# Moving the last gates and projections of a two-layer graph network into other places of the tail

## The chip, the cores and the metric

The kernel runs on one core of one Trainium2 chip. The metric is the device time of one execution in microseconds (us); the time of a kernel is the median of several executions.

## The reference, cut to what matters

There are 2048 nodes with 256 features each and a dense 2048 x 2048 adjacency that is mostly zeros. The first layer normalizes the adjacency's rows and adds the result to x, with a layer norm behind it. The change lies in the second layer, which is:

```python
def _L1_gnn_ref(x, adj_a, adj_b, W_sa, a_sa, W_gcnb, b_gcnb, Wa, ba, Wb, bb):
    type_sum_a = adj_a @ x
    type_sum_b = adj_b @ x
    attn_a = jax.nn.sigmoid(jnp.concatenate([type_sum_a, x], axis=1) @ Wa.T + ba)
    attn_b = jax.nn.sigmoid(jnp.concatenate([type_sum_b, x], axis=1) @ Wb.T + bb)
    h = x @ W_sa
    s_left = h @ a_sa[0, :Hd]
    s_right = h @ a_sa[0, Hd:]
    scores = s_left[:, None] + s_right[None, :]
    e = jnp.where(adj_a != 0, jnp.exp(-jax.nn.leaky_relu(scores, 0.01)), 0.0)
    attn = e / (jnp.sum(e, axis=1, keepdims=True) + 1e-05)
    x_a = attn @ h
    x_b = adj_b @ (x @ W_gcnb) + b_gcnb
    return jax.nn.sigmoid(attn_a * x_a + attn_b * x_b)
...
x = _layernorm(x + _L0_gnn_ref(x, adj), axis=-1)
x = _layernorm(x + _L1_gnn_ref(x, adj, adj, ...), axis=-1)
```

Both adjacencies of the second layer are the same matrix, so `adj @ x` is made once. It serves for the gates `attn_a` and `attn_b` and, multiplied by `W_gcnb`, for `x_b`.

## The kernel before, in words

**Tiling.** The nodes are 16 blocks of 128 rows. The second layer goes through them in 4 groups (`NG`) of 4 blocks (`GB`), and for each group through the 16 tiles of neighbours in 8 pairs (`PG`); a pair has a running number `m` from 0 to 31 (`NP` = 32). Every product is made of three matmuls of parts (high by high, low by high, high by low), by `three` at L940 to L943.

**What one group makes.** `agg_pair(m)` adds a pair's share of `adj @ x` to the PSUM tile `agg`. `exp_pair(m)` adds a pair's share of `e @ h` to `e_acc`, one PSUM bank for each of the four blocks; an additional column of ones in `h` gives the row sums of `e`. ScalarE and VectorE make the operands ahead of it: `exps`, `mask`, `exp_hi` and `exp_lo` for `e`, and `agg_to_hi` and `agg_to_lo` split the finished `agg` into `agg_hi` and `agg_lo`. `project_g(b)` multiplies block b of `agg` by the gate weights and `W_gcnb`, six matmuls into bank b % 2 of `g_out`. It waits for `agg_lo`, and by `nbp_done` for the neighbour step of the block that used the bank before it.

**Gates of two blocks.** `gated_neighbours(i)` on VectorE serves blocks 2i and 2i + 1. `logits(i)` adds the gate columns of `g_out` to those of the nodes, and waits for both projections. ScalarE makes a Tanh of it (`gates`), and VectorE makes the sigmoid of that (`attention`). ScalarE then scales the bias by the gate, once for each block (`gated_bias`), and VectorE makes `nb_part` = gate times `g_out` plus gated bias (`neighbours`, once for each block).

**Output of a batch.** A batch is a whole group for the first three groups and a single block for each of blocks 12 to 15 (batches 3 to 6). `combine` makes row sum, its inverse and the factor, each a short instruction on VectorE, and then `z` from `e_acc` and `nb_part`. ScalarE makes a Tanh (`final`). `sigmoid_sum` adds the residual, `moments` makes the statistics (`stats2`, `mv2`), GpSimd makes `rstd2` from the variance, and `finish` on VectorE scales the block. SyncE stores it, in the order of the batches.

**Order in the tail.** Each engine's order is written out by hand and each engine works it off in order; a wait holds everything behind it on that engine. For the last four pairs (`TAIL` = 4, `m` from 28 to 31) TensorE does not go through all four blocks for each pair, but makes four passes, one for each block r: pairs 28 to 31 for block 12, then for block 13, and so on. At the end of each pass `e_used` releases `combine` for that block. The projections of blocks 12 and 13 stand inside pair 30 of pass 0, those of 14 and 15 inside pair 30 of pass 1. VectorE makes the gates of blocks 12 and 13 (`gated_neighbours(6)`) ahead of the output of block 12, and those of 14 and 15 (`gated_neighbours(7)`) in one piece behind the `moments` of block 12. ScalarE has the same order in either kernel: Tanh of block 12, gates and two biases of blocks 14 and 15, Tanh of blocks 13, 14 and 15.

Of the kernel before, what the change touches and what calls it, by code (L numbers as in the profile page):

```python
# [7 lines left out]
def two_layer_gnn(nc, x, adj, adj_t, adj_t01, w_cat, wt_sa, a_cols, bias_row, out):  # L8
# [4 lines left out]
    NB = N // P  # L13
# [25 lines left out]
    NG = N // GN  # L39
    GB = GN // P  # L40
    PG = NB // 2
    NP = NG * PG
# [3 lines left out]
    TAIL = 4  # L46

    ctx = ExitStack()
    with ctx:
# [140 lines left out]
        def once(eng, s, value):  # L190
            if value > 0:
                eng.wait_ge(s, value)
# [21 lines left out]
        batches = [(g * GB, GB) for g in range(NG - 1)] + [(NB - GB + i, 1) for i in range(GB)]  # L214
# [393 lines left out]
        def _(dve):  # L608
# [182 lines left out]
            def logits(i):  # L791
                dve.wait_ge(g_done, 2 * i + 2)
                once(dve, tl_done, i)
                nc.vector.tensor_tensor(zl[:, :, :], g_out[:, :, D:D + 2], nodecols[:, 2 * i:2 * i + 2, GATES],
                                        ALU.add).then_inc(zl_done, 1)

            def attention(i):
                g = i // 2
                dve.wait_ge(tl_done, i + 1)
                nc.vector.tensor_scalar(attn[:, g % 2, 2 * (i % 2):2 * (i % 2) + 2, :], tl[:, :, :], 0.5, 0.5,  # L800
                                        ALU.mult, ALU.add).then_inc(attn_done, 1)

            def neighbours(b):
                dve.wait_ge(gb_done, b + 1)
                once(dve, z_done, GB * (b // GB))
                nc.vector.scalar_tensor_tensor(out=nb_part[:, b % GB, :], in0=g_out[:, b % 2, 0:D],
                                               scalar=attn[:, b // GB % 2, b % GB, 1:2], in1=gated_b[:, b % 2, :],
                                               op0=ALU.mult, op1=ALU.add).then_inc(nbp_done, 1)

            def gated_neighbours(i):  # L810
                logits(i)
                attention(i)
                neighbours(2 * i)
                neighbours(2 * i + 1)

            def combine(i):
                b, n = batches[i]
                g, s = b // GB, slice(b % GB, b % GB + n)
                if n == GB:
                    dve.wait_ge(e_used, PG * (g + 1))  # L820
                else:
                    dve.wait_ge(e_used, NP - TAIL + 1 + b % GB)
                once(dve, recip_done, i)
                if i == 0:
                    dve.wait_ge(qleft_done, 1)
                nc.vector.scalar_tensor_tensor(out=rrow[:, s], in0=q_left[:, b:b + n], scalar=SUM_EPS,
                                               in1=e_acc[:, s, D:D + 1].rearrange("p b o -> p (b o)"), op0=ALU.mult,
                                               op1=ALU.add).then_inc(row_done, 1)
                dve.wait_ge(row_done, i + 1)
                once(dve, coef_done, i)  # L830
                nc.vector.reciprocal(recip[:, s], rrow[:, s]).then_inc(recip_done, 1)
                dve.wait_ge(recip_done, i + 1)
                once(dve, z_done, b)
                nc.vector.tensor_tensor(coef[:, s], recip[:, s], attn[:, g % 2, s, 0:1].rearrange("p b o -> p (b o)"),
                                        ALU.mult).then_inc(coef_done, 1)
                dve.wait_ge(coef_done, i + 1)
                once(dve, out_stored, 16 * min(i, NG - 1))
                for r in range(b % GB, b % GB + n):
                    dve.wait_ge(nbp_done, g * GB + r + 1)
                    nc.vector.scalar_tensor_tensor(out=z[:, r, :], in0=e_acc[:, r, 0:D], scalar=coef[:, r:r + 1],  # L840
                                                   in1=nb_part[:, r, :], op0=ALU.mult, op1=ALU.add).then_inc(z_done, 1)

            def sigmoid_sum(i):

                b, n = batches[i]
                t = z[:, b % GB:b % GB + n, :]
                dve.wait_ge(th_done, i + 1)
                nc.vector.scalar_tensor_tensor(out=t, in0=t, scalar=0.5, in1=x1[:, b:b + n, :],
                                               op0=ALU.mult, op1=ALU.add).then_inc(y2_done, 1)

            def moments(i):
                b, n = batches[i]
                dve.wait_ge(y2_done, i + 1)
                for r in range(b % GB, b % GB + n):
                    nc.vector.bn_stats(stats2[:, r, :], z[:, r, :]).then_inc(st2_done, 1)
                for r in range(b % GB, b % GB + n):
                    dve.wait_ge(st2_done, b // GB * GB + r + 1)
                    nc.vector.bn_aggr(mv2[:, r, :], stats2[:, r, :]).then_inc(mv2_done, 1)

            def finish(i):  # L860
                b, n = batches[i]
                dve.wait_ge(rstd2_done, i + 1)
                for r in range(b % GB, b % GB + n):
                    nc.vector.tensor_scalar(z[:, r, :], z[:, r, :], mv2[:, r, 0:1], rstd2[:, r:r + 1], ALU.subtract,
                                            ALU.mult).then_inc(out_done, 1)
# [26 lines left out]
            for m in range(NP):  # L892
# [20 lines left out]
                    agg_to_lo(g)  # L913
                if kp in (6, 7) and m < NP - 1:
                    gated_neighbours(2 * g + kp - 6)
            n = len(batches)
            for i in range(NG - 1, n):
                combine(i)
                if i > NG - 1:
                    finish(i - 1)  # L920
                sigmoid_sum(i)
                moments(i)
                if i == NG - 1:
                    gated_neighbours(NB // 2 - 1)
            finish(n - 1)

        @block.tensor
        def _(pe):
# [11 lines left out]
            def three(dst, hi, lo, mv_hi, mv_lo, start, stop):  # L940
                nc.tensor.matmul(dst, hi, mv_hi, start=start, stop=False)  # L941
                nc.tensor.matmul(dst, hi, mv_lo, start=False, stop=False)  # L942
                return nc.tensor.matmul(dst, lo, mv_hi, start=False, stop=stop)  # L943
# [117 lines left out]
            def exp_blocks(m, j, r):  # L1061
                t = 2 * (m % PG) + j
                rs = slice(r * P, (r + 1) * P)
                return three(e_acc[:, r, 0:EC], e_hi[m % RING][:, j, rs], e_lo[m % RING][:, j, rs], h_hi[:, t, :], h_lo[:, t, :],
                             t == 0, t == NB - 1)

            def exp_ready(m):
                pe.wait_ge(elo_done, m + 1)
                if m // PG == 0:
                    pe.wait_ge(hlo_done, 2 * (m % PG) + 2)  # L1070
                if m == 0:
                    pe.wait_ge(h_pad, 3)
                    pe.wait_ge(lo_done, ALL_PARTS)
                    pe.wait_ge(y_done, NB)
# [11 lines left out]
            def project_g(b):  # L1086
                g = b // GB
                pe.wait_ge(agglo_done, KT * (g + 1))
                if b == 0:
                    pe.wait_ge(xtlo_done, NB)  # L1090
                if b == 1:
                    pe.wait_ge(hlo_done, NB)
                once(pe, nbp_done, b - 1)
                rs = slice((b % GB) * P, (b % GB + 1) * P)
                for k in range(KT):
                    last = three(g_out[:, b % 2, 0:GC], agg_hi[:, k, rs], agg_lo[:, k, rs], w_hi[:, k, HC:WC],
                                 w_lo[:, k, HC:WC], k == 0, k == KT - 1)
                last.then_inc(g_done, 1)
# [20 lines left out]
            for r in range(GB):  # L1119
                for m in range(NP - TAIL, NP):  # L1120
                    if r == 0:
                        exp_ready(m)
                    for j in range(2):
                        last = exp_blocks(m, j, r)
                        if r < 2 and m == NP - 2:
                            project_g(NB - GB + 2 * r + j)
                last.then_inc(e_used, 1)


# [39 lines left out]
```

## Time and profile before

| what | before |
|---|---|
| median of 3 executions (lowest, highest) | 350.80 us (350.71, 351.02) |
| profiled execution, whole | 350.48 us |
| its span, first to last instruction | 348.7 us |
| TensorE busy (matmuls) | 337.7 us, 97% |
| VectorE busy | 274.5 us, 79% |
| ScalarE busy | 264.4 us, 76% |
| GpSimd busy | 58.7 us, 17% |
| granted TensorE clock, mean | 0.995 |

Matmuls are pipelined: one of a block takes 0.28 us from start to its modelled end, and the next starts 0.12 us behind it, so times between starts tell how long a stretch of TensorE takes. Times in the rows are counted from the span's start. In the timeline "x2" is two instructions merged, whose time runs from the start of the first to the end of the last. A tile's name tells the operation: `zl` is written by the logits, `tl` by the Tanh of the gates, `attn` by the attention gates, `gated_b` by the gated bias, `rrow` by the row sum.

### The profile page before, as it was taken

The page shows a single profiled execution, that of the slowest core. Times are in us where ns is not written, and L with a number is a line of the kernel's source. Part 1 is how long each engine was busy: PE and PEld are TensorE (multiplying, and loading weights), DVE is VectorE, ACT ScalarE, POOL GpSimd, SP SyncE. Part 2 cuts the span into 40 slices and gives each one's busy share as a digit, 9 for nine tenths or more (in the row PEclk, how much of TensorE's full clock was granted, in tenths as well). Part 3 has the DMA queues.
Part 4 walks back from the last instruction along what each step waited for, and adds up shares of the span by engine and source line. Part 5 has one row for each costly group of instructions (what it writes and reads, how often), then busy time and mean ns, then how long its engine had stood idle before and what let it go on. Part 6 is the DMA issues. An engine that isn't in the chain of part 4 may idle for free.

```text
span 348.7 us, 6502 instructions
## 1 busy us (share of the span) xinstructions
PE 337.7 (97%) x2460; PEld 320.3 (92%) x2460; DVE 274.5 (79%) x478; ACT 264.4 (76%) x364; POOL 58.7 (17%) x113
## 2 busy tenths in 40 slices
PE   8998999999999999999999999999999999999991
PEld 7898999999999999988989889999989899898991
DVE  3678988888888888776886778977579977688775
ACT  4768678888888883779998879988868997597630
POOL 1326232222322222220000002000003000020002
PEclk9999999999999999999999999999999999999997
DMA  7965333353375102312436761532303622111001
GB/s 231 373 241 227 121 122 123 121 160 125 127 121 180 78 1 105 139 60 84 158 20 194 75 137 62 180 123 75 107 0 113 190 90 93 63 61 60 2 9 51
DMA packets 13662, 40.14 MB, mean 115 GB/s; under 512 B 3392, under 2 KB 5568, under 8 KB 11968
## 3 DMA queue, kind: packets, MB, share of 16 engines
q1 hardware_dynamic: 13632, 39.74, 37.0%
q8 instruction: 19, 0.31, 0.4%
q14 instruction: 11, 0.09, 0.1%
HBM read 37.63 MB, written 2.11 MB: 114 GB/s over the span
## 4 chain that ended last, share of the span: by engine, by line
PE 69%; DVE 10%; DMA 8%; ACT 7%; issue 4%; POOL 1%; SPq 1%; POOLq 0%; ACTq 0%; DVEq 0%
PE e_acc L941 12%; PE e_acc L943 12%; PE e_acc L942 12%; PE agg L943 5%; PE agg L941 5%; PE agg L942 5%; PE agg L937 3%; PE e_acc L937 3%; DMA sl_scratch<-nodecols 3%; DVE e_lo L782 3%; PE g_out L941 2%; PE e_acc L992 2%; DMA sl_rows<-sl_scratch 2%; PE g_out L943 2%; PE g_out L942 2%
## 5 line engine op out<-in xcount | busy, mean ns | idle before, releaser
L943 PE MATMUL e_acc<-h_hi,e_lo 128*128 128x258 f32 x256 | 72.3, 282 | 0.0
L942 PE MATMUL e_acc<-h_lo,e_hi 128*128 128x258 f32 x256 | 72.2, 282 | 0.0
L941 PE MATMUL e_acc<-h_hi,e_hi 128*128 128x258 f32 x256 | 72.2, 282 | 0.0
L941 PE MATMUL e_acc<-x_hi,blk_hi 128*128 128x256 f32 x224 | 64.2, 286 | 0.0
L943 PE MATMUL e_acc<-x_hi,blk_lo 128*128 128x256 f32 x224 | 63.0, 281 | 0.0
L942 PE MATMUL e_acc<-x_lo,blk_hi 128*128 128x256 f32 x224 | 62.8, 280 | 0.0
L782 DVE TENSOR_TENSOR e_lo<-e,e_hi 128x1024 fp32r<-128x1024 f32 x32 | 39.2, 1224 | 19.8 <-ACT e_hi L523 19.6
L941 PE MATMUL agg<-ct_hi,x_hi 128*128 128x512 f32 x128 | 50.4, 393 | 0.0
L943 PE MATMUL agg<-ct_hi,x_lo 128*128 128x512 f32 x128 | 50.2, 392 | 0.0
L942 PE MATMUL agg<-ct_lo,x_hi 128*128 128x512 f32 x128 | 50.1, 391 | 0.0
L942 PEld LDWEIGHTS e_acc<-h_lo,e_hi 128*128 128x128 f32 x256 | 48.4, 189 | 1.1
L941 PEld LDWEIGHTS e_acc<-h_hi,e_hi 128*128 128x128 f32 x256 | 48.3, 189 | 1.1
L943 PEld LDWEIGHTS e_acc<-h_hi,e_lo 128*128 128x128 f32 x256 | 48.4, 189 | 0.0
L501 ACT ACTIVATE e<-sl_rows,nodecols 128x512 f32<-128x512 f32 x64 | 42.7, 716 | 3.7 <-DVE e_lo L782 3.6
L513 ACT ACTIVATE e<-e,nodecols 128x512 f32<-128x512 f32 x64 | 42.7, 716 | 0.0
L943 PEld LDWEIGHTS e_acc<-x_hi,blk_lo 128*128 128x128 f32 x224 | 42.3, 189 | 0.0
L942 PEld LDWEIGHTS e_acc<-x_lo,blk_hi 128*128 128x128 f32 x224 | 42.3, 189 | 0.0
L941 PEld LDWEIGHTS e_acc<-x_hi,blk_hi 128*128 128x128 f32 x224 | 42.1, 188 | 0.0
L772 DVE TENSOR_TENSOR ct_lo<-c,ct_hi 128x1024 fp32r<-128x1024 f32 x32 | 38.8, 1215 | 4.0 <-ACT ct_hi L490 3.7
L777 DVE SCALAR_TENSOR_TENSOR e<-c,e 128x1024 f32<-128x1024 f32 x32 | 39.1, 1223 | 1.5 <-ACT e L513 1.2
L621 DVE SCALAR_TENSOR_TENSOR inc<-pos,scale,rows 128x1024 f32<-128x1024 int8 x28 | 35.8, 1277 | 1.6 <-POOL scale L338 1.6
L490 ACT CAST ct_hi<-c 128x1024 fp32r<-128x1024 f32 x32 | 33.2, 1041 | 1.7 <-DMA c<-adj_t 1.6
(125 smaller groups left out, 655.0 us busy)
## 6 DMA issues: line engine op xcount, KB each, us to landing
c<-adj_t SPq DMA_DIRECT2D x32, 512.0 KB, 3.4
rows<-adj SPq DMA_DIRECT2D x13, 1024.0 KB, 4.8
x<-x SPq DMA_DIRECT2D x3, 512.0 KB, 6.2
rows<-adj_t SPq DMA_DIRECT2D x3, 512.0 KB, 5.6
out<-z SPq DMA_DIRECT2D x3, 512.0 KB, 3.3
rows<-adj SPq DMA_DIRECT2D x2, 512.0 KB, 5.7
sl_rows<-sl_scratch SPq DMA_DIRECT2D x4, 256.0 KB, 5.1
w_f<-w_cat SPq DMA_DIRECT2D x1, 520.0 KB, 6.6
```

What stands on the lines that cost most here:

```text
L490: nc.scalar.copy(flat(ct_hi[m % RING]), flat(c[m % 4])).then_inc(cthi_done, 1)
L501: nc.scalar.activation(e[m % 2][:, j, :], sl_rows[:, g * GN:(g + 1) * GN], ACT.Relu, bias=nodecols[:, 2 * kp + j, RIGHT:RIGHT + 1]).then_i ...
L513: nc.scalar.activation(e[m % 2][:, j, :], e[m % 2][:, j, :], ACT.Exp, scale=SLOPE - 1.0, bias=nodecols[:, t, NEG_RIGHT:NEG_RIGHT + 1]).the ...
L621: nc.vector.scalar_tensor_tensor(out=inc[:, cs], in0=pos[b % 2][:, cs], scalar=scale[:, :], in1=rows[:, b % 3, cs], op0=ALU.mult, op1=ALU. ...
L772: nc.vector.tensor_tensor(flat(ct_lo[m % RING]), flat(c[m % 4]), flat(ct_hi[m % RING]).bitcast(F32), ALU.subtract).then_inc(ctlo_done, 1)
L777: nc.vector.scalar_tensor_tensor(out=flat(e[m % 2]), in0=flat(c[m % 4]), scalar=0.0, in1=flat(e[m % 2]), op0=ALU.not_equal, op1=ALU.mult). ...
L782: nc.vector.tensor_tensor(flat(e_lo[m % RING]), flat(e[m % 2]), flat(e_hi[m % RING]).bitcast(F32), ALU.subtract).then_inc(elo_done, 1)
L937: last = nc.tensor.transpose(turned[i][:, t * P:(t + 1) * P], inc[:, c], ident[:, :])
L941: nc.tensor.matmul(dst, hi, mv_hi, start=start, stop=False)
L942: nc.tensor.matmul(dst, hi, mv_lo, start=False, stop=False)
L943: return nc.tensor.matmul(dst, lo, mv_hi, start=False, stop=stop)
L992: last = nc.tensor.matmul(pos_acc[b] if kind[0] == "p" else acc[b][:, 0:EC], left, (x_hi if kind[1] == "h" else x_lo)[:, t, :], start=t == ...
```

## The change

On TensorE, all four projections of the last group leave the middle of pair 30. Those of blocks 12 and 13 now stand behind pair 29 of pass 0, and those of blocks 14 and 15 behind pair 28 of pass 1. On VectorE, `gated_neighbours(7)` is no longer one piece. Its `logits` stands behind the `combine` of block 12, its `attention` behind the `sigmoid_sum` of block 12, and its two `neighbours` between the `combine` and the `sigmoid_sum` of block 13. The `finish` of block 12 moves from behind the `combine` of block 13 to behind that of block 14, where the `finish` of block 13 stands too. The order on ScalarE, GpSimd and SyncE is not changed, and no instruction is added or removed.

```diff
--- before.py
+++ after.py
@@ -913,16 +913,28 @@
                     agg_to_lo(g)
                 if kp in (6, 7) and m < NP - 1:
                     gated_neighbours(2 * g + kp - 6)
-            n = len(batches)
-            for i in range(NG - 1, n):
-                combine(i)
-                if i > NG - 1:
-                    finish(i - 1)
-                sigmoid_sum(i)
-                moments(i)
-                if i == NG - 1:
-                    gated_neighbours(NB // 2 - 1)
-            finish(n - 1)
+
+            i, last = NG - 1, NB // 2 - 1
+            combine(i)
+            logits(last)
+            sigmoid_sum(i)
+            attention(last)
+            moments(i)
+            combine(i + 1)
+            neighbours(2 * last)
+            neighbours(2 * last + 1)
+            sigmoid_sum(i + 1)
+            moments(i + 1)
+            combine(i + 2)
+            finish(i)
+            finish(i + 1)
+            sigmoid_sum(i + 2)
+            moments(i + 2)
+            combine(i + 3)
+            finish(i + 2)
+            sigmoid_sum(i + 3)
+            moments(i + 3)
+            finish(i + 3)
 
         @block.tensor
         def _(pe):
@@ -1122,8 +1134,9 @@
                         exp_ready(m)
                     for j in range(2):
                         last = exp_blocks(m, j, r)
-                        if r < 2 and m == NP - 2:
-                            project_g(NB - GB + 2 * r + j)
+                    if (r, m) in ((0, NP - 3), (1, NP - TAIL)):
+                        project_g(NB - GB + 2 * r)
+                        project_g(NB - GB + 2 * r + 1)
                 last.then_inc(e_used, 1)
```

## Rows read from the trace of the kernel before

**Rows 1.** busy time, clock by stretch: us, then each engine's busy us, PEclk, DMA share, GB/s
```profile
326.70:341.70 15.00, 14.87 (x122) 14.45 (x120) 11.10 (x33) 5.13 (x12) 1.50 (x4) 1.00 0.03 9
341.70:345.00 3.30, 0.00 (x1) 0.00 (x0) 3.00 (x10) 0.42 (x1) 0.74 (x2) 1.00 0.15 49
```

**Rows 2.** timeline of TensorE in the four passes: start us, us, engine, operation
```profile
328.07 0.29 PE L943 MATMUL e_acc<-h_hi,e_lo 128*128 128x258 f32 x1
...
328.84 0.39 PE L941 MATMUL g_out<-w_hi,agg_hi 128*128 128x258 f32 x1
...
330.63 0.28 PE L943 MATMUL g_out<-w_hi,agg_lo 128*128 128x258 f32 x1
...
331.35 0.28 PE L943 MATMUL e_acc<-h_hi,e_lo 128*128 128x258 f32 x1
...
333.25 0.29 PE L941 MATMUL g_out<-w_hi,agg_hi 128*128 128x258 f32 x1
...
335.66 0.28 PE L943 MATMUL e_acc<-h_hi,e_lo 128*128 128x258 f32 x1
...
338.54 0.28 PE L943 MATMUL e_acc<-h_hi,e_lo 128*128 128x258 f32 x1
...
341.42 0.28 PE L943 MATMUL e_acc<-h_hi,e_lo 128*128 128x258 f32 x1
```

**Rows 3.** the same timeline, weight loads of TensorE
```profile
328.84 0.19 PEld L941 LDWEIGHTS g_out<-w_hi,agg_hi 128*128 128x128 f32 x1 [0.34 <-DVE agg_lo L788]
...
333.14 0.19 PEld L941 LDWEIGHTS g_out<-w_hi,agg_hi 128*128 128x128 f32 x1
```

**Rows 4.** the same timeline, VectorE; in brackets idle time and its releaser
```profile
327.51 1.28 DVE L788 TENSOR_TENSOR agg_lo<-agg,agg_hi 128x512 fp32r<-128x512 f32 x2
328.71 1.22 DVE L782 TENSOR_TENSOR e_lo<-e,e_hi 128x1024 fp32r<-128x1024 f32 x1
330.95 0.16 DVE L794 TENSOR_TENSOR zl<-g_out,nodecols 128x4 f32<-128x4 f32 x1 [1.02 <-PE g_out L943]
331.38 0.17 DVE L800 TENSOR_SCALAR attn<-tl 128x4 f32<-128x4 f32 x1 [0.27 <-ACT tl L536]
332.13 0.89 DVE L806 SCALAR_TENSOR_TENSOR nb_part<-g_out,attn,gated_b 128x256 f32<-128x256 f32 x2 [0.58 <-ACT gated_b L543]
332.93 0.14 DVE L826 SCALAR_TENSOR_TENSOR rrow<-q_left,e_acc 128x1 f32<-128x1 f32 x1
...
333.51 0.48 DVE L840 SCALAR_TENSOR_TENSOR z<-e_acc,coef,nb_part 128x256 f32<-128x256 f32 x1
334.47 0.43 DVE L848 SCALAR_TENSOR_TENSOR z<-z,x 128x256 f32<-128x256 f32 x1 [0.48 <-ACT z L555]
334.93 0.43 DVE L855 BATCH_NORM_STATS2 stats<-z 128x6 f32<-128x256 f32 x1
...
335.50 0.14 DVE L794 TENSOR_TENSOR zl<-g_out,nodecols 128x4 f32<-128x4 f32 x1
...
337.46 0.14 DVE L826 SCALAR_TENSOR_TENSOR rrow<-q_left,e_acc 128x1 f32<-128x1 f32 x1
...
340.02 0.14 DVE L826 SCALAR_TENSOR_TENSOR rrow<-q_left,e_acc 128x1 f32<-128x1 f32 x1
...
342.58 0.14 DVE L826 SCALAR_TENSOR_TENSOR rrow<-q_left,e_acc 128x1 f32<-128x1 f32 x1
```

**Rows 5.** the same timeline, ScalarE and GpSimd
```profile
331.58 0.91 ACT L543 ACTIVATE gated_b<-b_bc,attn 128x256 f32<-128x256 f32 x2 [0.24 <-DVE attn L800]
...
340.47 0.56 POOL L386 TENSOR_TENSOR rstd<-var,minus_half 128x1 f32<-128x1 f32 x1
```

**Rows 6.** timeline of earlier groups: VectorE, a weight load of TensorE, VectorE
```profile
198.06 0.88 DVE L806 SCALAR_TENSOR_TENSOR nb_part<-g_out,attn,gated_b 128x256 f32<-128x256 f32 x2 [0.58 <-ACT gated_b L543]
...
198.66 0.19 PEld L941 LDWEIGHTS g_out<-w_hi,agg_hi 128*128 128x128 f32 x1 [0.51 <-issue]
...
314.43 1.37 DVE L864 TENSOR_SCALAR z<-z,mv,rstd 128x256 f32<-128x256 f32 x4
```

## The prediction

> **What bounds the kernel now.** I began with the busy times by stretch. TensorE works 14.87 of the last 15.00 us of its stream [rows 1], so until about 341.7 us the end can come sooner only if TensorE has less to do or waits less; the change gives it the same 24 block matmuls per pass and the same 24 projection matmuls (six per block). Behind its end lie 7 us in which it does nothing. So I read who decides when those 7 us begin: the TensorE timeline of the four passes and, beside it, VectorE's.
>
> The passes end with the matmuls that start at 331.35, 335.66, 338.54 and 341.42 [rows 2]. Between the last two lie 24 matmuls in 2.88 us, 0.12 each. A consumer on VectorE starts 0.32 after the start of the last matmul that it waits for (330.63 for the projection, 330.95 for the logits) [rows 2, 4], so the blocks are ready for `combine` at 331.67, 335.98, 338.86 and 341.74. `combine` of the four blocks starts with the row sum, at 332.93, 337.46, 340.02 and 342.58 [rows 4]. **VectorE lags TensorE** by 1.26, 1.48, 1.16 and 0.84 us. From the last start, 342.58, everything to the end is one serial chain (combine, Tanh, sum, statistics, rstd, last scaling, store); it takes 6.12 us of the 348.7 and the change leaves it as it is. So the change can win at most the last lag, 0.84 us, less what it does to TensorE's end.
>
> Why VectorE lags: after the statistics of block 12 it makes the gates of blocks 14 and 15 in one piece, from 335.50 to 337.46 [rows 4], 1.96 us, in which it waits for ScalarE twice, as in the chain before (0.27 ahead of 331.38, 0.58 ahead of 332.13). Later blocks take 2.56 us of VectorE each against 2.88 of TensorE, so the lag shrinks by about 0.32 per block and is not gone by the end.
>
> **The change, part by part.**
>
> *Projections of blocks 12 and 13 (pass 0), ahead of pair 30 instead of inside it.* They don't start sooner. They need agg_lo, whose second half ends at 327.51 + 1.28 = 328.79, and the projection's weight load starts at 328.84 after a wait [rows 3, 4]. TensorE now gets there behind pair 29, whose last matmul starts at 328.07, instead of behind the three matmuls of pair 30 that followed it [rows 2]. These (0.36 us) move behind the projections. The wait grows from about 0.3 to about 0.65 us, and all that TensorE does after the projections is **0.36 us later**: the passes end with matmuls at 331.71, 336.02, 338.90 and 341.78, ready for `combine` at 332.03, 336.34, 339.22 and 342.10. Taken away, on the other hand, are the three matmuls between the two projections: block 13's last one starts at 330.27 instead of 330.63. Pair 31's e_lo is done at 328.71 + 1.22 = 329.93 [rows 4], before TensorE comes to it.
>
> The longer idle stretch could cost clock. The rows give 1.00 for the whole of 326.7 to 341.7 with the present wait in it, and still 1.00 in 341.7 to 345, where TensorE does nothing for 3.3 us [rows 1]. I count zero for it.
>
> *Gates of blocks 12 and 13.* Unchanged in order; they start 0.36 sooner with the projection: logits 330.59, neighbour steps 331.77 and 332.17, row sum of block 12 at 332.57 (from 330.95, 332.13 and 332.93 [rows 4]).
>
> *Projections of blocks 14 and 15 (pass 1), behind pair 28.* Six matmuls into the pass: 331.83 + 0.72 = 332.55, and its weight load 0.11 before it (333.14 ahead of 333.25 [rows 2, 3]). **This is the change's one new tight wait**: projection 14 waits for the first neighbour step of block 12, which ends at 331.77 + 0.48 = 332.25. The nearest row for the way back to TensorE is an earlier group, where the step began at 198.06 and the weight load came at 198.66 [rows 6]: 0.60 from start to load, so 332.37, against 332.44 wanted. Slack about 0.06 us. Bounds: nothing if the row holds, below nothing is excluded since TensorE can't be earlier than its own stream, and every 0.1 us that the step is late costs 0.1. I take zero. Projection 15 follows at 333.27 and waits for the second step, ready at 332.77: 0.4 slack. Its last matmul starts at 333.87, so the logits of 14 and 15 can run at 334.19.
>
> *VectorE's new order.* `combine` of block 12 from 332.57; its output step starts 0.58 behind (332.93 to 333.51 [rows 4]), 333.15 to 333.63. Then the logits of the last two blocks **hold VectorE until 334.19**; queued behind them is the sum of block 12, which could have run at 334.11, 0.96 behind the output step as at 333.51 and 334.47 [rows 4]. Cost 0.17, then sum 334.28, attention gates 334.62 (0.43 behind their logits, as 330.95 and 331.38), statistics 334.74 and VectorE free at 335.31 (0.46 behind the sum and 0.57 behind the statistics, as 334.47, 334.93 and 335.50 [rows 4]). Block 13 is not ready until 336.34: **VectorE has caught up, with 1.03 us to spare**, which covers all of that 0.17.
>
> `combine` of 13: 336.34, output step 336.92. In the hole where VectorE waited for its Tanh now go the two neighbour steps, at 337.32 and 337.72 (the pair takes 0.80 to the next instruction, 332.13 to 332.93 [rows 4]). ScalarE has made their two biases by then: 0.20 behind the attention gates and 0.91 long [rows 4, 5], from 334.82 to 335.73. The sum comes at 338.12 instead of 337.88, statistics 338.58, row sum of block 14 possible at 339.15. Block 14 is ready at 339.22: margin 0.07.
>
> `combine` of 14: output step 339.80 to 340.28. Both finishes go into the next hole: 340.20 and 340.52 (four in 1.37 us, 0.41 each, so 0.32 apart [rows 6]). The second needs an rstd from GpSimd: it ended at 340.47 + 0.56 = 341.03, 1.01 behind VectorE's freeing at 340.02 [rows 4, 5], so here by 340.16. Sum 340.84, statistics 341.30, free at 341.87. Block 15 is ready at 342.10: margin 0.23. SyncE's stores of blocks 12 and 13 come later, by about 1.8 us for the first; nothing waits for them but the end, and the last store follows the last scaling as before. GpSimd's order stays.
>
> **Sum.** Last `combine` at 342.10 instead of 342.58: 0.48 us less, which is 0.84 of lag removed less 0.36 of TensorE lost to the longer wait. The profiled execution took 350.48 us, a span of 348.7 and 1.78 around it; it becomes 350.0. It was 0.32 below the median of 350.8, so on the median's level the forecast is **350.3 us**.
>
> **The rivals.**
>
> *VectorE does not fit the steps into the holes.* If an instruction started only when the one before had ended, the neighbour steps would lie at 337.43 and 337.94, the row sum of block 14 at 339.57, the finishes at 340.66 and 341.10, and the last row sum at 342.66: 0.08 later than now, 350.9 us. Against it: four finishes in 1.37 us where end to end they would take 4 x 0.41 = 1.64, and the two neighbour steps in 0.89 instead of 0.96 [rows 4, 6]. The Trainium skill, page "VectorE: DVE Perf Modes", section "The DRAIN you can't avoid", says that the next instruction does not start until the pipe empties, and excepts one that is not held. The trace shows the exception on these very instructions, so its general rule gets a small chance: 0.08. Halfway, with one margin lost (the 0.07 ahead of block 14 or the 0.23 ahead of block 15), it would be about 350.6 us: 0.12.
>
> *TensorE does not lose the 0.36.* If agg_lo comes as much sooner, the last `combine` starts at 341.74 and the gain is the whole lag of 0.84: 350.0 us. For it: only that executions of this kernel differ by 0.3 us; against it: no instruction ahead of agg_lo is moved on VectorE or ScalarE. Chance 0.15. That the projections come sooner, as the change puts it, is half true in any case: the first two gain nothing at their start.
>
> *Slower: TensorE stalls ahead of projection 14.* Place: the wait for the first neighbour step. Point from which it decides: the step 0.06 late starts the stall, and some 0.4 late, with the 0.11 that a restart costs (the matmul at 328.84 took 0.39, others 0.28 [rows 2]), uses up the gain. With the gate chain late by its own length, 1.18 (330.95 to 332.13 [rows 4]), the change would be 1.18 - 0.06 + 0.11 - 0.48 = 0.75 in the red, 351.55 us. Against it: in that chain VectorE and ScalarE have nothing else to do, they wait for one another alone [rows 4, 5]. Chance 0.05.
>
> **How the numbers follow.** Forecast 0.60, larger gain 0.15, half 0.12, no room 0.08, stall 0.05. About 0.2% (0.7 us) is what a measurement of this kernel can tell from no change. Faster by more than that is the larger gain and the edge of the forecast, where runs differ by some 0.15 to either side: 0.15 + 0.03 = 0.18. Slower by more: the stall, 0.05. Within: 0.77. The range takes in the larger gain and, on the other side, no room: 349.9 to 350.9, which leaves out the stall and the edges.
>
> **What would show it.** Right: the first projection still starts at agg_lo's end with a wait of about 0.65 us; pass ends 0.36 later than the four above; no TensorE gap ahead of projection 14; VectorE idle before the row sums of blocks 13, 14 and 15, ended by TensorE; last row sum about 0.5 sooner and the 6.1 us behind it unchanged. Wrong: a TensorE gap in pass 1, row sums that start straight behind the statistics of the block before, or a clock below 1.00 before 341.7.

## The result and the profile after

| | before | changed |
|---|---|---|
| median of 15 executions each, same comparison | 350.59 us | 349.87 us |
| lowest to highest | 350.05 to 351.31 | 348.88 to 350.54 |
| ratio to before, 95% interval | | 0.9978 (0.9971 to 0.9986) |
| profiled execution, span | 350.48, 348.7 us | 350.16, 348.4 us |

By the ratio the changed kernel takes 0.77 us less (0.22%, interval 0.14% to 0.29%); the two medians differ by 0.72. Forecast were 350.3 us in a range from 349.9, so the median lies 0.03 us below the range, and the ratio's interval lies on both sides of the 0.2% that the prediction took as the limit of what can be told. The traces show that the tail did what was forecast. All of the tail hangs on the split of the last `agg`, so I count times from the start of `agg_lo`: 327.51 in the kernel before [rows 4], 327.63 in the changed one.

TensorE's timeline of the changed kernel (start us, us, engine, operation), with the lines that answer to [rows 2]. The bracket holds idle time and its releaser.

```profile
328.19 0.28 PE L955 MATMUL e_acc<-h_hi,e_lo 128*128 128x258 f32 x1
328.97 0.39 PE L953 MATMUL g_out<-w_hi,agg_hi 128*128 128x258 f32 x1 [0.49 <-DVE agg_lo L788]
...
330.40 0.28 PE L955 MATMUL g_out<-w_hi,agg_lo 128*128 128x258 f32 x1
...
331.83 0.28 PE L955 MATMUL e_acc<-h_hi,e_lo 128*128 128x258 f32 x1
...
332.56 0.28 PE L955 MATMUL e_acc<-h_hi,e_lo 128*128 128x258 f32 x1
332.68 0.28 PE L953 MATMUL g_out<-w_hi,agg_hi 128*128 128x258 f32 x1
...
336.14 0.28 PE L955 MATMUL e_acc<-h_hi,e_lo 128*128 128x258 f32 x1
...
339.03 0.28 PE L955 MATMUL e_acc<-h_hi,e_lo 128*128 128x258 f32 x1
...
341.92 0.28 PE L955 MATMUL e_acc<-h_hi,e_lo 128*128 128x258 f32 x1
```

The first projection still starts at agg_lo's end. The matmul ahead of it starts 0.78 earlier (328.19 to 328.97), against 0.41 in the kernel before (from 328.43, three matmuls of 0.12 behind 328.07, to 328.84 [rows 2]). Block 13's last projection matmul starts at 330.40 (forecast 330.27 on the trace of before). The ends of the passes, 331.83, 336.14, 339.03 and 341.92, are the forecast 331.71, 336.02, 338.90 and 341.78 plus the 0.12 us by which agg_lo starts later, to within 0.02. Ahead of projection 14 (332.56 to 332.68) there is no gap.

VectorE's timeline of the changed kernel, in answer to [rows 4]:

```profile
327.63 1.28 DVE L788 TENSOR_TENSOR agg_lo<-agg,agg_hi 128x512 fp32r<-128x512 f32 x2
...
332.70 0.14 DVE L826 SCALAR_TENSOR_TENSOR rrow<-q_left,e_acc 128x1 f32<-128x1 f32 x1
...
334.30 0.16 DVE L794 TENSOR_TENSOR zl<-g_out,nodecols 128x4 f32<-128x4 f32 x1 [0.55 <-PE g_out L955]
...
336.46 0.15 DVE L826 SCALAR_TENSOR_TENSOR rrow<-q_left,e_acc 128x1 f32<-128x1 f32 x1 [0.99 <-PE e_acc L955]
...
337.45 0.87 DVE L806 SCALAR_TENSOR_TENSOR nb_part<-g_out,attn,gated_b 128x256 f32<-128x256 f32 x2
...
339.36 0.16 DVE L826 SCALAR_TENSOR_TENSOR rrow<-q_left,e_acc 128x1 f32<-128x1 f32 x1
...
340.34 0.73 DVE L864 TENSOR_SCALAR z<-z,mv,rstd 128x256 f32<-128x256 f32 x2
...
342.24 0.15 DVE L826 SCALAR_TENSOR_TENSOR rrow<-q_left,e_acc 128x1 f32<-128x1 f32 x1 [0.16 <-PE e_acc L955]
```

The row sum of block 12 comes at 332.70 and the second logits at 334.30, as forecast (332.57 and 334.19, plus 0.12). The neighbour steps (337.45) and the finishes (340.34) lie in pairs in the waits of other blocks. Blocks 13 and 15 wait for TensorE (0.99 and 0.16 us), where before no row sum of the four waited. For block 14 the timeline shows no idle time, but its row sum starts 0.33 behind the last matmul of its pass (339.03 to 339.36), and the chain that ended last (each instruction followed back to what released it) goes through TensorE there. Two pieces of that chain (start, us, what):

```profile
339.19 0.14 PE e_acc L955
339.36 0.17 DVE rrow L826
```

So VectorE has caught up, and the last row sum starts 0.32 behind TensorE's last matmul. From agg_lo it lies at 342.24 - 327.63 = 14.61 us, against 342.58 - 327.51 = 15.07 before: **0.46 us less, where 0.48 was worked out**. What follows the last row sum takes 6.16 us of the span (6.12 before; the spans are given to 0.1 us). The same chain names the store of an output as what released the last output step at 342.82. The program waits there only for the stores of the first three groups, and the step starts 0.20 behind the factor (342.62), as in the kernel before, so no wait for a store is shown.

Clock and busy time of the two stretches, in answer to [rows 1]:

```profile
326.70:341.70 15.00, 14.51 (x121) 14.30 (x120) 11.47 (x34) 5.25 (x12) 1.50 (x4) 1.00 0.00 1
341.70:345.00 3.30, 0.50 (x5) 0.29 (x3) 2.67 (x10) 0.42 (x1) 0.76 (x3) 1.00 0.34 113
```

TensorE is idle for 0.49 us in the first of them instead of 0.13. The granted clock is 1.00 as before, the level of 2.4 GHz.

### The profile page after: what moved, and what is told of

Read it like the earlier page. It is cut to its first block, busy times and chain, and to the rows that moved or that the text cites. A ratio compares the mean times of both kernels' runs of the same rounds, so it can differ in the third digit from the quotient of the medians.

```text
span 348.4 us, 6502 instructions
## 1 busy us (share of the span) xinstructions
PE 337.0 (97%) x2460; PEld 319.2 (92%) x2460; DVE 274.0 (79%) x478; ACT 264.5 (76%) x364; POOL 59.0 (17%) x113
## 4 chain that ended last, share of the span: by engine, by line
PE 79%; DVE 10%; DMA 5%; issue 2%; ACT 1%; POOL 1%; POOLq 0%; SPq 0%; ACTq 0%; DVEq 0%
PE e_acc L953 15%; PE e_acc L955 15%; PE e_acc L954 15%; PE agg L953 7%; PE agg L954 7%; PE agg L955 7%; PE e_acc L949 3%; PE agg L949 3%; DMA rows<-adj_t 3%; PE g_out L953 2%; PE g_out L955 2%; PE g_out L954 2%; DMA rows<-adj 2%; DVE e_lo L782 2%; DVE e L777 1%
## 5 line engine op out<-in xcount | busy, mean ns | idle before, releaser
L523 ACT CAST e_hi<-e 128x1024 fp32r<-128x1024 f32 x32 | 33.2, 1038 | 0.8 <-DVE e L777 0.7
```

The lines of the kernel that those rows point to most:

```text
L523: nc.scalar.copy(flat(e_hi[m % RING]), flat(e[m % 2])).then_inc(ehi_done, 1)
```

## The experiments

The tail gives 0.46 us and the first comparison (the one above) 0.77. The theory T of the runs below is that the tail is all, and the rest is spread between executions. Its rival U is that the change also speeds up something ahead of the tail. Further rivals concern which half of the change pays. Results first; the last two columns are the measured ratio and what the tail alone would give for it (its difference to 15.07 us, divided by 350.6).

| kernel | agg_lo starts | from agg_lo to last row sum, expected | measured | ratio to before, 95% interval | from the tail |
|---|---|---|---|---|---|
| before | 327.51 | | 15.07 | | |
| before_again | 327.66 | | 15.09 | 0.9997 (0.9987 to 1.0008) | 1.0001 |
| changed | 327.63 | 14.59 | 14.61 | 0.9978 (0.9971 to 0.9986) | 0.9987 |
| after_again | 327.23 | 14.61 | 14.60 | 0.9990 (0.9978 to 1.0003) | 0.9987 |
| after_third | 328.10 | 14.6 | 14.62 | 1.0003 (0.9989 to 1.0018) | 0.9987 |
| pe_alone | 328.18 | 14.71 | 14.73 | 0.9982 (0.9969 to 0.9996) | 0.9990 |
| dve_alone | 327.43 | 14.33 or 14.23 | 14.24 | 0.9979 (0.9970 to 0.9989) | 0.9976 |
| first_back | 327.76 | 14.23 | 14.26 | 0.9978 (0.9954 to 1.0002) | 0.9977 |
| later_projections | 328.41 | 13.85 | 13.88 | 0.9955 (0.9939 to 0.9970) | 0.9966 |
| later_again | 328.60 | 13.88 | 13.89 | 0.9973 (0.9960 to 0.9987) | 0.9966 |
| one_pair_earlier | 328.83 | 15.26 | 15.26 | 1.0010 (0.9992 to 1.0028) | 1.0005 |

**The two kernels again** (before_again, after_again, after_third: no edit).

> The kernel before, unchanged, timed against itself. Theory T (the change works in the tail alone: 0.46 us less from agg_lo of the last group to the last row sum, and the rest of the measured 0.77 us is the spread between executions): ratio 1.000, interval of about 0.07% to either side, and the start of agg_lo differs between executions by some tenths of a us. Rival U (the change also makes something ahead of the tail faster by about 0.3 us): the same here; the start of agg_lo lies near 327.5 in every look at this program.

> The changed kernel, unchanged, timed again. T: from agg_lo to the last row sum 14.61 us as in the first look, ratio near 0.9987 (0.46 us), interval towards 1 from the 0.9978 of the first time. U: ratio again 0.9978 (0.77 us), and agg_lo earlier than in the kernel before by about 0.3 us.

> The changed kernel once more, for the size of its gain and the spread ahead of the tail. T: agg_lo to last row sum 14.6 us again, ratio 0.9987, and a start of agg_lo anywhere from 327.2 to 328.9. U: ratio 0.9978 and agg_lo about 0.3 us ahead of the other programs of this job.

The tail of the changed kernel repeats to 0.02 us in three executions, and that of the kernel before in two. The three comparisons of the same changed kernel gave 0.9978, 0.9990 and 1.0003, which is 0.9990 in the mean; 0.9987 lies inside the second interval, 0.0001 above the first and 0.0002 below the third, so one comparison differs from the next by more than the intervals say. Over all nine comparisons of edited kernels the measured ratio lies between 0.0011 below and 0.0016 above what the tail gives, and 0.0001 above it in the mean: a gain of 0.0009 ahead of the tail, as U wants it, is not there on average. The start of agg_lo shows no sign of U that repeats. It is 327.23, 327.63 and 328.10 with the change, 327.51 and 327.66 without it; after_again starts 0.43 ahead of before_again, as U would have it, but the changed kernel of the first comparison 0.12 behind the kernel before, and after_third latest of all five.

**The projections alone** (pe_alone): the kernel before with this edit of TensorE only.

```diff
                     for j in range(2):
                         last = exp_blocks(m, j, r)
-                        if r < 2 and m == NP - 2:
-                            project_g(NB - GB + 2 * r + j)
+                    if (r, m) in ((0, NP - 3), (1, NP - TAIL)):
+                        project_g(NB - GB + 2 * r)
+                        project_g(NB - GB + 2 * r + 1)
```

> Only the projections are moved; VectorE keeps its order of before. T: all of VectorE's chain starts 0.36 us sooner with the logits of blocks 12 and 13, and it stays behind TensorE to the end: row sums straight behind the moments of the block before, agg_lo to last row sum 15.07 - 0.36 = 14.71 us, TensorE's end 0.36 later than before, ratio 0.9990. Rival (the larger part of the gain comes from the projections): 14.6 or less. U tied to TensorE's code: another 0.3 us ahead of agg_lo.

VectorE's timeline of this kernel, the row sums and the second chain of gates:

```profile
328.18 1.28 DVE L788 TENSOR_TENSOR agg_lo<-agg,agg_hi 128x512 fp32r<-128x512 f32 x2
...
333.25 0.15 DVE L826 SCALAR_TENSOR_TENSOR rrow<-q_left,e_acc 128x1 f32<-128x1 f32 x1
...
335.81 0.14 DVE L794 TENSOR_TENSOR zl<-g_out,nodecols 128x4 f32<-128x4 f32 x1
...
337.78 0.15 DVE L826 SCALAR_TENSOR_TENSOR rrow<-q_left,e_acc 128x1 f32<-128x1 f32 x1
...
340.35 0.14 DVE L826 SCALAR_TENSOR_TENSOR rrow<-q_left,e_acc 128x1 f32<-128x1 f32 x1
...
342.91 0.14 DVE L826 SCALAR_TENSOR_TENSOR rrow<-q_left,e_acc 128x1 f32<-128x1 f32 x1
```

As T had it: the second chain of gates stands in one piece from 335.81 to 337.78, no row sum waits for TensorE, and the whole chain runs 0.35 us sooner from agg_lo (333.25 - 328.18 = 5.07 for the first row sum, 332.93 - 327.51 = 5.42 before). The end follows with 14.73. TensorE's last matmul lies 14.30 us behind the start of agg_lo, 13.91 before. So the moved projections help a VectorE that is late, although they make TensorE later. The ratio of this run, 0.9982, lies 0.0008 below what the tail gives, as the rival that ties U to TensorE's code asked for; but agg_lo starts late here, at 328.18, and after_again and after_third, which have the same edit on TensorE, lie 0.0003 and 0.0016 above.

**VectorE's order alone** (dve_alone): the changed kernel with the edit above undone.

> Only VectorE's order is changed; the projections stay in pair 30. T: TensorE's end stays as before, so it does not lose the 0.36 us; the logits of blocks 14 and 15 hold VectorE until 335.26 (on the clock of the trace of before), row sum of block 13 at 336.4, and VectorE catches up to within 0.1 us by the last block: agg_lo to last row sum 14.33 us (14.23 if it is TensorE's end that releases it), ratio 0.9979, better than the whole change. Rival (the moved projections are what makes the new order pay): 14.6 or more, no better than the whole change.

VectorE's timeline of this kernel, the logits of blocks 14 and 15 and the last row sum:

```profile
327.43 1.28 DVE L788 TENSOR_TENSOR agg_lo<-agg,agg_hi 128x512 fp32r<-128x512 f32 x2
...
335.18 0.16 DVE L794 TENSOR_TENSOR zl<-g_out,nodecols 128x4 f32<-128x4 f32 x1 [1.27 <-PE g_out L955]
...
341.67 0.15 DVE L826 SCALAR_TENSOR_TENSOR rrow<-q_left,e_acc 128x1 f32<-128x1 f32 x1
```

The logits hold VectorE to 335.18 (335.26 on the trace of before, where agg_lo starts 0.08 later), and still the last row sum comes at 14.24 us, 0.37 sooner than with both halves. TensorE's last matmul in this kernel starts at 341.35, 0.32 ahead of the last row sum. So the rival falls: once VectorE has the new order, moving the projections to where the change puts them **costs** what TensorE loses ahead of agg_lo. The medians of the same comparison agree for this kernel and the changed one (349.77 and 350.14 in after_again, 0.37 apart). They could not have told it from pe_alone, though (349.75), whose tail is 0.49 us longer.

**Blocks 12 and 13 back** (first_back): the changed kernel with this edit.

```diff
                         last = exp_blocks(m, j, r)
-                    if (r, m) in ((0, NP - 3), (1, NP - TAIL)):
-                        project_g(NB - GB + 2 * r)
-                        project_g(NB - GB + 2 * r + 1)
+                        if (r, m) == (0, NP - 2):
+                            project_g(NB - GB + j)
+                    if (r, m) == (1, NP - 3):
+                        project_g(NB - GB + 2)
+                        project_g(NB - GB + 3)
```

> VectorE's new order; the projections of blocks 12 and 13 back inside pair 30 of pass 0, those of blocks 14 and 15 behind pair 29 of pass 1. T: the 0.36 us that the change loses in front of agg_lo is not lost, TensorE's last matmul lies as in the kernel before (13.9 us behind the start of agg_lo), VectorE waits for it, agg_lo to last row sum 14.23 us, 0.84 less than before, ratio 0.9976. Rival (VectorE cannot follow so much sooner an end): 14.5 or more, with row sums straight behind the moments.

14.26 against 14.23, with TensorE's last matmul 13.94 us behind the start of agg_lo and VectorE waiting 0.16 us for it: the 0.36 us comes back, as in dve_alone, where the projections of 14 and 15 stand elsewhere (in pair 30).

**One pair later** (later_projections, later_again): the changed kernel with one line edited.

```diff
-                    if (r, m) in ((0, NP - 3), (1, NP - TAIL)):
+                    if (r, m) in ((0, NP - 2), (1, NP - 3)):
```

> VectorE's new order, but the projections one pair later than in the change: blocks 12 and 13 behind pair 30 of pass 0, blocks 14 and 15 behind pair 29 of pass 1. Theory T (the last row sum starts 0.32 us behind TensorE's last matmul, and that is late by what TensorE waits for agg_lo): TensorE arrives at the first projection 0.07 us behind agg_lo's end, so the wait of 0.65 us and the restart of 0.11 are gone; last matmul 0.76 us sooner than in the change, first gate chain not later, the neighbour step of block 12 ready 0.07 us before projection 14 wants it. agg_lo to last row sum 14.61 - 0.76 = 13.85 us, 1.2 us less than before, ratio 0.9965. Rival (projections made sooner are what pays): slower than the change, 14.6 us or more.

> The projections one pair later than in the change, once more, beside the change on one chip. T: agg_lo to last row sum 13.88 us, ratio to the kernel before 0.9966, and 0.73 us less than the changed kernel beside it.

TensorE's timeline of later_projections:

```profile
329.70 0.28 PE L955 MATMUL e_acc<-h_hi,e_lo 128*128 128x258 f32 x1
329.82 0.32 PE L953 MATMUL g_out<-w_hi,agg_hi 128*128 128x258 f32 x1
329.97 0.28 PE L954 MATMUL g_out<-w_lo,agg_hi 128*128 128x258 f32 x1
...
341.97 0.28 PE L955 MATMUL e_acc<-h_hi,e_lo 128*128 128x258 f32 x1
```

VectorE's timeline of the same kernel:

```profile
328.41 1.28 DVE L788 TENSOR_TENSOR agg_lo<-agg,agg_hi 128x512 fp32r<-128x512 f32 x2
...
342.29 0.15 DVE L826 SCALAR_TENSOR_TENSOR rrow<-q_left,e_acc 128x1 f32<-128x1 f32 x1 [0.16 <-PE e_acc L955]
```

With all of pair 30 ahead of the first projection, TensorE reaches it just as agg_lo ends: it starts 0.12 us behind the matmul before (329.70 to 329.82), which is the pace, and the one behind it is 0.03 late. The last row sum comes at 13.88 us, 1.19 less than before and 0.73 less than with the change, although the projections start 0.07 later from agg_lo (329.82 - 328.41 = 1.41, 1.34 with the change). Both intervals hold the tail's 0.9966, and both lie below 1. Beside the change in one comparison the medians differ by 0.60 us (350.04 for later_again, 350.64 for after_third), where 0.73 was expected. **This version beats both kernels**, the change by the tails of two traces against three and by that one difference.

**One pair earlier** (one_pair_earlier): the changed kernel with the projections of 14 and 15 ahead of pair 28.

```diff
                 for m in range(NP - TAIL, NP):
+                    if (r, m) == (1, NP - TAIL):
+                        project_g(NB - GB + 2)
+                        project_g(NB - GB + 3)
                     if r == 0:
                         exp_ready(m)
...
-                    if (r, m) in ((0, NP - 3), (1, NP - TAIL)):
-                        project_g(NB - GB + 2 * r)
-                        project_g(NB - GB + 2 * r + 1)
+                    if (r, m) == (0, NP - 3):
+                        project_g(NB - GB)
+                        project_g(NB - GB + 1)
```

> The changed kernel with the projections of blocks 14 and 15 one pair earlier still, ahead of pair 28 of pass 1. T (the wait of projection 14 for the neighbour step of block 12 has about 0.06 us of slack where the change puts it): 0.72 us earlier the projection must stall, about 0.65 us; all that TensorE does behind it is later by that, agg_lo to last row sum 14.61 + 0.65 = 15.26 us, 0.2 more than before, ratio 1.0005 with the gain of the change all gone. Rival (the slack is larger than worked out, or the stall is filled by what VectorE has to do anyway): 14.6 to 14.9 us.

TensorE's matmuls in the timeline of this kernel:

```profile
333.06 0.28 PE L955 MATMUL e_acc<-h_hi,e_lo 128*128 128x258 f32 x1
333.73 0.35 PE L953 MATMUL g_out<-w_hi,agg_hi 128*128 128x258 f32 x1 [0.40 <-DVE nb_part L806]
```

Its weight load in the same timeline:

```profile
333.70 0.19 PEld L953 LDWEIGHTS g_out<-w_hi,agg_hi 128*128 128x128 f32 x1 [0.58 <-issue]
```

VectorE in the same timeline:

```profile
328.83 1.28 DVE L788 TENSOR_TENSOR agg_lo<-agg,agg_hi 128x512 fp32r<-128x512 f32 x2
...
333.10 0.88 DVE L806 SCALAR_TENSOR_TENSOR nb_part<-g_out,attn,gated_b 128x256 f32<-128x256 f32 x2 [0.58 <-ACT gated_b L543]
...
344.09 0.16 DVE L826 SCALAR_TENSOR_TENSOR rrow<-q_left,e_acc 128x1 f32<-128x1 f32 x1 [0.16 <-PE e_acc L955]
```

The stall that the prediction named as its slower rival is here: 0.67 us from matmul to matmul where the pace is 0.12, ended by the neighbour step of block 12. It starts at 333.10 and the weight load follows at 333.70, the same 0.60 that [rows 6] gave. All behind it is 0.65 later, and the gain is gone (15.26 us, 0.19 more than before). In the change this wait is met with 0.06 us to spare by the working, and no gap is seen.

## Why the prediction was wrong

**What bounds the end: right.** The lag of VectorE behind TensorE was what could be won; the last row sum now starts 0.32 behind TensorE's last matmul, the distance that [rows 2, 4] gave.

**The 0.36 us that TensorE loses: right.** The last matmul lies 341.92 - 327.63 = 14.29 us behind agg_lo's start, 341.42 - 327.51 = 13.91 before: 0.38. first_back gives it back, and later_projections takes the rest of the wait away too. The rival "TensorE does not lose the 0.36", to which the measured time comes nearest with its 350.0 us, is not what happened.

**The steps in VectorE's holes: right.** The pair of neighbour steps took 0.87 us and the pair of finishes 0.73, where two of 0.48 and two of 0.41 end to end are 0.96 and 0.82. The general rule in the Trainium skill, page "VectorE: DVE Perf Modes", section "The DRAIN you can't avoid", that the next instruction waits for an empty pipe, does not describe them; the exception in the same section, for instructions that are not held, does. The margin ahead of the last block, counted as the prediction counts it (VectorE free 0.57 behind the start of the statistics), came out at 0.24 us against 0.23: statistics at 341.43, row sum at 342.24.

**Projection 14's wait: right**, in place and in size, by one_pair_earlier.

**From the sum to a time: wrong.** This is the step that failed, in two places. The forecast set 0.48 us off against the median of three executions, 350.80, whose three values lie 0.31 apart, and allowed that "runs differ by some 0.15 to either side". In the comparison the kernel before stood at 350.59, which is 0.21 of the miss of 0.45 (350.32 unrounded to 349.87); in the three later comparisons the same kernel stood at 350.60, 351.23 and 350.84. The medians then differ by 0.72 instead of 0.48, the other 0.24. Single executions of the changed kernel cover 348.88 to 350.54, and the ratio of one and the same program came out at 0.9978, 0.9990 and 1.0003. A range that ends 0.4 below the forecast has no room for a moved level and a comparison that errs to the same side. The odd 0.3 us of the first result, beyond what the tail gives, is therefore best read as spread, since the tails repeat, the other two comparisons gave less than 0.46 us (0.35, and 0.1 more than before) and agg_lo does not start earlier in any way that repeats. That is an argument: no run shows directly what made these 0.3 us, and their cause stays open.

## What to carry to other kernels

Where a consumer engine lags behind the bottleneck, breaking a dependent chain up and laying its steps into the waits of other chains pays until the bottleneck's own end binds; from there on, only what the bottleneck itself waits for counts. Moving an operation sooner on the bottleneck cost time here, once its consumer kept up, because its operand was not ready: the work that would have filled the wait goes behind it, and of the places tried here the best was the first at which the operand is there (0.73 us better than the change). And a change of a few tenths of a microsecond is read from a stretch that starts at a common event, not from medians whose level moves as much.

## What the runs showed that was not expected

The stretch ahead of the tail, whose instructions and order are the same in every one of these programs, is far less repeatable than the tail. In 11 profiled executions agg_lo started between 327.23 and 328.83, 1.6 us apart, while equal tails agreed to 0.02.

Part of the spread comes with the first loads. The kernel before, ScalarE's first cast of a whole quarter of x in the timeline:

```profile
8.79 1.05 ACT L414 CAST x_hi<-x 128x1024 fp32r<-128x1024 f32 x1 [1.55 <-DMA x<-x]
```

The same in later_projections:

```profile
9.62 1.05 ACT L414 CAST x_hi<-x 128x1024 fp32r<-128x1024 f32 x1 [2.03 <-DMA x<-x]
```

Over the 11 executions the wait for x lay between 0.94 and 2.03 us, and VectorE's first large sum of the adjacency started between 18.64 and 20.46. But these starts do not settle agg_lo: the shortest wait, 0.94, belongs to later_again, whose agg_lo is the second latest, at 328.60. The sums of the two kernels above start 1.82 apart, their agg_lo 0.90.

Another part arises in the second layer. In after_again and after_third, two executions of one program, the first group's agg is split at the same time (183.48 and 183.40). Then ScalarE casts the next tile of the adjacency, first line after_again, second line after_third:

```profile
186.29 1.05 ACT L490 CAST ct_hi<-c 128x1024 fp32r<-128x1024 f32 x1 [1.00 <-DMA c<-adj_t]
187.54 1.05 ACT L490 CAST ct_hi<-c 128x1024 fp32r<-128x1024 f32 x1 [2.34 <-DMA c<-adj_t]
```

The cast comes 1.25 us later in after_third, and TensorE is then idle for 1.06 us ahead of a projection:

```profile
199.33 0.35 PE L953 MATMUL g_out<-w_hi,agg_hi 128*128 128x258 f32 x1 [1.06 <-DVE nb_part L806]
```

In after_again TensorE has no idle time between 183 and 208. At the last agg_lo the two stand 0.87 apart (327.23 and 328.10). So most of the difference between them goes with a load in the middle of the kernel, which the change does not touch; why that load is late is not shown.
